# A fused adaLN block on one core: the expert stage adds the residuals and writes the output itself

## The chip, the cores and the metric

The kernel runs on one core of a Trainium2 chip. The metric is the device time of one execution in microseconds (us). Before the change three runs gave 1372.72, 1375.21 and 1375.29 us, so the median is 1375.21 us. Engine names: PE is TensorE, DVE is VectorE, ACT is ScalarE, POOL is GpSimd, SP is SyncE, which here only issues DMAs. A "q" behind a name (SPq) is the sequencer of that engine.

## The reference

The input is x of 32 batches x 256 tokens x 128 features. A modulation vector per batch gives six rows (sa, ca, ga, sb, cb, gb). Then:

```python
h = layernorm(x) * (1 + ca) + sa
x = x + ga * linear_attention(h)
h = layernorm(x) * (1 + cb) + sb
r = h + attention(rmsnorm(h))                # causal, 16 heads of 8
y = expert[argmax(gate(rmsnorm(r)))](rmsnorm(r))   # 4 experts, 128 -> 512 -> 128, relu, biases
x = x + gb * (r + y)
```

The last line is the one that the change moves. r is called the sum here (the residual sum of the second block), y is the expert's result, gb the gate, and the x of the last line the first result (the output of the first block).

## The kernel before, in words

Everything is float32, 128 rows (tokens) to a tile, 64 tiles in the order of the tokens. The kernel has five stages.

**Linear attention**, two batches a turn, leaves the first result in SBUF (`x_res`).

**Second attention** (from 441 us): a software pipeline over 32 batches. One turn of `body` issues eight slots, and in each slot the different engines work on batches that lie up to seven turns apart (NORM is four ahead, ROUTE three behind). The order of the work is written out by hand: every engine has its own `body` and waits on semaphores. `turns` runs the first turns unrolled, then a hardware loop of three batches a pass, then the last ones unrolled. At its end each batch has the sum in `r_res` (DVE, L1413), the normed row in `a2` with the token's number in column 128 (L1389, L1090), and DVE finds for each token a row in the region of its expert. POOL then writes the 128-row tiles of `a2` with an indirect DMA into those rows of `rows_dram` (L1105), 129 floats a row.

SP's queue in a turn: the modulation rows of a batch to come (L943), the three parts of the keys to DRAM (L936), the maxima out and in again (L951, L959), the stacked queries and keys back in (L969 to L972), and the three parts of the next queries (L936).

Before the first turn SP writes four spare tiles of filler rows to `rows_dram` (L920).

**Plan**: after the last batch POOL scatters four filler tiles that pad each region (L1112). DVE works out for each of 68 sorted tiles its first row and its expert into `table` (L1447 to L1467).

**Expert stage**: a pipeline over the 68 sorted tiles, four tiles to a pass of the loop. In turn i:

- SP (L982 to L988) waits for tile i-1's `to` copy, loads the row number of tile i+3 from `table` into a register (`row`, L911) and issues the load of its 128 rows (`xs`, four buffers).
- PE (L1716 to L1747) transposes tile i+1, then makes the output of tile i-2 (bias and four blocks of w2 against `hidT`), then the hidden layer of tile i (four bias matmuls, four blocks of w1). An f32 matmul is two instructions, so these are 8 of L1732 and 8 of L1745.
- ACT copies the transposed tile out of PSUM (L1231), copies the result of tile i-2 to `ys` (L1237) and applies relu (L1242).
- DVE (L1469 to L1489) loads the expert number of tile i+1 and copies that expert's w1 and b1 into place (L1475, L1476), copies the token numbers of tile i to `to` (L1482), loads the expert number of tile i-1 again and copies w2 and b2 (L1487, L1488). `to` of tile n waits until the write of tile n-4 has landed.
- POOL scatters `ys` of tile i-2 to the rows of its tokens in `y_dram` (L1121).

**Output stage**, 16 turns of two batches (L995 to L1013 on SP, L1494 to L1509 on DVE), starts when all of `y_dram` has landed. It loads y and the gate, and DVE adds the sum, multiplies by the gate and adds the first result, with three operations of 128x512. SP stores the result to `out`.

`wait(eng, name, n)` makes an engine wait until step `name` of tile or batch n is done, and `apart` is a semaphore increment that keeps two waits on separate instructions.

Of the kernel before, what the change touches and what calls it, by code (L numbers as in the profile page):

```python
# [15 lines left out]
P = 128  # L16
# [627 lines left out]
BATCH_TURNS = (-4, 6, 27, B + 2, B, 3, 3)  # L644
TILE_TURNS = (-3, 4, SORTED_TILES - 4, SORTED_TILES + 1, SORTED_TILES, 4, 2)
OUT_TURNS = (-2, 2, B // 2 - 2, B // 2, B // 2, 2, 2)


def feed_forward_constants(nc, ctx, a):
# [31 lines left out]
    filler = sb("filler", [P, D + 2 * NE])  # L681
# [36 lines left out]
def feed_forward(nc, out, x_res, ident, mhalf, rowmod_dram, constants):  # L718
# [21 lines left out]
    with ExitStack() as ctx:  # L740
# [5 lines left out]
        def sem(name):  # L746
# [48 lines left out]
        sqk = sb("sqk", [P, TB, D])  # L795
# [3 lines left out]
        a2 = [sb(f"a2_{n}", [P, TB, D + 1]) for n in range(3)]  # L799
# [28 lines left out]
        ys = [rt2[:, n // 2, n % 2 * D:(n % 2 + 1) * D] for n in range(4)]  # L828
        gat = [o_sb[:, 2 * n:2 * n + 2, :].rearrange("p b (t d) -> p b t d", t=TB) for n in range(2)]
        gate = [rt1[:, n, :].rearrange("p (b d) -> p b d", b=2) for n in range(2)]  # L830
        fin1, fin2, res = ([pexp[:, n, x * 2 * T:(x + 1) * 2 * T].rearrange("p (b t d) -> p b t d", b=2, t=TB)
                            for n in range(2)] for x in range(3))
        to = [sb(f"to{n}", [P, 1], U32) for n in range(4)]
# [12 lines left out]
        rows_dram = nc.dram_tensor("rows_dram", (NE * REGION + NE * P, D + 1), F32, kind="Internal").ap()  # L846
        y_dram = nc.dram_tensor("y_dram", (B * T + 2 * NE * P, D), F32, kind="Internal").ap()
# [68 lines left out]
        def _(sp):  # L916
# [22 lines left out]
            def body(i, on_):  # L939
# [859 lines left out]
```

## Time and profile before

| what | us |
|---|---|
| median of the three runs | 1375.21 |
| lowest and highest | 1372.72, 1375.29 |
| the profiled execution's own time | 1373.22 |
| its span, first to last instruction | 1371.0 |
| linear attention | 0 to 441 |
| second attention | 441 to 1148 |
| plan, until the first expert matmul | 1148 to 1159 |
| expert stage | 1159 to 1326 |
| output stage | 1326 to 1371 |
| PE busy | 1076.1 (78%) |
| DVE busy | 969.5 (71%) |
| POOL busy | 658.1 (48%) |
| ACT busy | 642.8 (47%) |

The span is what the trace covers. The profiled execution took 2.2 us more than its span, and 2.0 us less than the median of the runs. Busy time counts instructions that compute, not waits or DMA issues. The mean granted clock of PE over the span was 0.937 of full speed.

### The profile page before, as it was taken

The page shows a single profiled execution, that of the slowest core. Times are in us where ns is not written, and L with a number is a line of the kernel's source. Part 1 is how long each engine was busy: PE and PEld are TensorE (multiplying, and loading weights), DVE is VectorE, ACT ScalarE, POOL GpSimd, SP SyncE. Part 2 cuts the span into 40 slices and gives each one's busy share as a digit, 9 for nine tenths or more (in the row PEclk, how much of TensorE's full clock was granted, in tenths as well). Part 3 has the DMA queues.
Part 4 walks back from the last instruction along what each step waited for, and adds up shares of the span by engine and source line. Part 5 has one row for each costly group of instructions (what it writes and reads, how often), then busy time and mean ns, then how long its engine had stood idle before and what let it go on. Part 6 is the DMA issues. An engine that isn't in the chain of part 4 may idle for free.

```text
span 1371.0 us, 34018 instructions
## 1 busy us (share of the span) xinstructions
PE 1076.1 (78%) x9664; PEld 770.8 (56%) x9664; DVE 969.5 (71%) x2464; ACT 642.8 (47%) x1553; POOL 658.1 (48%) x1056
## 2 busy tenths in 40 slices
PE   3778888888875378888888888888888873999950
PEld 1456455454644246565566656666566552999950
DVE  2858788777874478887887877887887733555547
ACT  2433444545341236566565656656556551444420
POOL 0522222122222547677677777777676553344420
PEclk9889999999997589999999999999999995999985
DMA  7100000000000354434434434434443401221138
GB/s 215 37 5 5 8 4 8 4 8 4 4 8 4 74 113 105 94 90 101 93 91 95 102 85 92 104 89 92 99 96 87 82 11 30 56 57 54 57 89 245
DMA packets 112770, 92.43 MB, mean 67 GB/s; under 512 B 12739, under 2 KB 104547, under 8 KB 109318
## 3 DMA queue, kind: packets, MB, share of 16 engines
q1 hardware_dynamic: 108358, 82.75, 25.6%
q0 software_dynamic: 4352, 8.96, 2.0%
q8 instruction: 28, 0.46, 0.1%
q14 instruction: 32, 0.26, 0.1%
HBM read 51.44 MB, written 39.44 MB: 66 GB/s over the span
## 4 chain that ended last, share of the span: by engine, by line
PE 18%; issue 14%; POOL 12%; DVE 8%; DMA 7%; ACT 6%; SPq 1%; POOLq 1%; ACTq 1%; DVEq 0%
PE PS L1745 5%; PE PS L1732 5%; ACT pexp L1138 4%; DMA qs<-negmax_dram 3%; POOL rt L1058 3%; POOL rows_dram L1105 2%; POOL pexp L1036 2%; PE PS L1742 1%; DVE nm L1278 1%; ACT parts L1150 1%; PE PS L1534 1%; DMA rt<-rowmod_dram 1%; DMA o_sb<-y_dram 1%; PE PS L1557 1%; PE PS L1521 1%
## 5 line engine op out<-in xcount | busy, mean ns | idle before, releaser
L1278 DVE TENSOR_REDUCE nm<-PS 128x2 f32<-128x512 f32 (+1 forms) x384 | 255.6, 684 | 76.5 <-PE PS L1574 43.4
L1138 ACT ACTIVATE pexp<-PS 128x512 f32<-128x512 f32 x384 | 214.0, 592 | 115.5 <-PE PS L1534 71.6
L1036 POOL TENSOR_SCALAR_AFFINE_SELECT pexp<-pexp 128x512 f32<-128x512 f32 x256 | 164.0, 641 | 111.3 <-ACT pexp L1138 110.4
L1121 POOL DMA_INDIRECT y_dram<-rt,to x68 | 66.7, 980 | 103.4 <-ACT rt L1237 80.5
L1557 PE MATMUL PS<-pexp,v 128*32 128x256 f32 (+1 forms) x2048 | 110.4, 333 | 1.3 <-ACT o_sb L1144 0.9
L1582 PE MATMUL PS<-ks,qs 128*128 128x256 bf16 x512 | 99.4, 277 | 0.0
L1534 PE MATMUL PS<-qs,ks 128*128 128x256 bf16 x512 | 83.0, 278 | 12.3 <-DMA qs<-negmax_dram 11.0
L1577 PE MATMUL PS<-above_sb,ident_b 128*128 128x256 bf16 x256 | 71.7, 280 | 23.8 <-DVE nm L1278 20.7
L221 POOL TENSOR_SCALAR ln_ve<-ln_mv 128x4 f32<-128x4 f32 x16 | 3.7, 230 | 168.5 <-DVE ln_mv L367 168.5
L564 PE MATMUL PS<-qg_bd,kg 128*128 128x512 f32 x128 | 59.1, 604 | 26.9 <-DVE sg L429 25.1
L1557 PEld LDWEIGHTS PS<-pexp,v 128*32 128x32 f32 x2048 | 53.8, 109 | 45.3 <-issue 19.2
L1745 PE MATMUL PS<-pexp 128*128 128x128 f32 x544 | 76.7, 285 | 0.0
L1105 POOL DMA_INDIRECT rows_dram<-a,row_at x64 | 65.0, 1015 | 23.1 <-issue 19.8
L1732 PE MATMUL PS<-o_sb,pexp 128*128 128x128 f32 x544 | 75.2, 281 | 0.0
L237 POOL TENSOR_TENSOR x_res<-x_res,yg 128x512 f32 (+1 forms) x16 | 20.3, 1266 | 108.8 <-DVE yg L403 108.8
L1150 ACT ACTIVATE parts<-rt 128x256 bf16<-128x256 f32 x64 | 26.7, 416 | 97.6 <-POOL rt L1058 97.5
L1242 ACT ACTIVATE pexp<-PS 128x512 f32<-128x512 f32 x68 | 40.6, 597 | 59.6 <-PE PS L1745 45.3
L550 PE MATMUL PS<-wvg,hT 128*128 128x512 f32 x128 | 60.8, 619 | 9.7 <-DVE og L472 9.7
L1475 DVE COPY pexp<-w 128x512 f32 x68 | 32.7, 481 | 49.8 <-PE PS L1745 34.2
L1745 PEld LDWEIGHTS PS<-pexp 128*128 128x128 f32 x544 | 67.3, 195 | 0.0
L1732 PEld LDWEIGHTS PS<-o_sb,pexp 128*128 128x128 f32 x544 | 66.1, 192 | 0.4
L319 ACT ACTIVATE sq<-PS 128x1024 f32<-128x1024 f32 x16 | 16.4, 1025 | 103.9 <-PE PS L593 103.9
(235 smaller groups left out, 2901.4 us busy)
## 6 DMA issues: line engine op xcount, KB each, us to landing
parts_dram<-parts SPq DMA_DIRECT2D x64, 192.0 KB, 2.1
qs<-parts_dram SPq DMA_DIRECT2D x32, 384.0 KB
ks<-parts_dram SPq DMA_DIRECT2D x32, 384.0 KB
parts_dram<-parts SPq DMA_DIRECT2D x64, 128.0 KB, 1.8
pexp<-rows_dram SPq DMA_DIRECT2D x68, 64.5 KB, 1.8
mod_bc<-rowmod_dram SPq DMA_DIRECT2D x32, 128.0 KB
parts_dram<-parts SPq DMA_DIRECT2D x64, 64.0 KB, 1.5
o_sb<-y_dram SPq DMA_DIRECT2D x16, 256.0 KB, 3.8
```

Of the source, the lines that this page charges most:

```text
L550: pe.matmul(PS[:, 4 + j, :], hT[:, j * P:(j + 1) * P], wvg[:, :], start=True, stop=True)\
L1036: pool.affine_select(out=buf, in_=buf, compare_op=ALU.is_ge, fill=0.0, base=0, pattern=[[0, 4], [1, P]], channel_multiplier=-1).then_inc(S ...
L1105: pool.indirect_dma_start(rows_dram[:, :], bass.IndirectOffsetOnAxis(row_at[:, t:t + 1], 0), a2[s.par][:, t, :], None).then_inc(rows_out, 16)
L1121: pool.indirect_dma_start(y_dram[:, :], bass.IndirectOffsetOnAxis(to[n.c % 4][:, 0:1], 0), ys[n.c % 4][:, :], None).then_inc(y_out[n.c % 4 ...
L1138: act.activation(pexp[:, hg % 2, x * 512:(x + 1) * 512], PS[:, PB[g % 2], :], ACT.Exp, scale=float(MD) ** -0.5).then_inc(S["prob_ready"], 1)
L1278: dve.tensor_reduce(to, PS[:, XB[g % 2], :].rearrange("p (h k) -> p h k", h=heads), AX.X, ALU.max, negate=True)\
L1534: mm = pe.matmul(bank[:, c * T:(c + 1) * T], k[:, 4 * hg + 2 * x + c, 0:P], q[:, 4 * hg + 2 * x + c, :], start=True, stop=True)
L1557: mm = pe.matmul(PS[32 * c:32 * c + 32, OB, o], v1[s.par][:, kt, rd, e, c, :], pexp[:, hg % 2, pr], start=(kt == 0 and e == 0), stop=(kt = ...
L1577: pe.matmul(bank.rearrange("p (h k) -> p h k", h=2)[:, :, P:2 * P], ident_b[:, :], above[:, :].unsqueeze(1).broadcast_to([P, 2, P]), start ...
L1582: mm = pe.matmul(bank[:, c * T:(c + 1) * T], q[:, h, P:2 * P], k[:, h, :], start=False, stop=True, skip_group_check=True)
L1732: mm = pe.matmul(bank, hidT[n.par][:, m, :], w2_now[n.par][:, m, :], start=False, stop=(m == HT - 1))
L1745: mm = pe.matmul(PS[:, HB[n.par], m * P:(m + 1) * P], w1_now[n.par][:, m * P:(m + 1) * P], xsT[n.par][:, :], start=False, stop=True, skip_ ...
```

## The change

What it does, part by part:

- A row of `rows_dram` has 513 floats instead of 129: the normed row, the token number, then the sum, the gate and the first result (`ROW`, `RES`, `GB`, `XR`).
- `a2` has the same layout. DVE writes the sum into it (was: into `r_res`), after waiting for the row writes of three batches before. SP fills the gate and the first result with two more DMAs a batch. The row write on POOL waits for them too.
- The expert stage loads only the first 129 floats of a row as before, and SP issues a second load a tile, `rest`, of the other 384, with a row number loaded anew.
- DVE loads the expert number once a tile and copies w1, then b1 and b2 in one, then w2. It then adds the sum to the result in PSUM and multiplies by the gate. ACT's copy to `ys` is gone. POOL adds the first result, then scatters to `out` itself, and rows of fillers fall out by a bounds check.
- `y_dram` and the whole output stage are gone.
- The buffers of the expert stage lie in the now free query and key stacks. Junk outputs of ACT's squares and POOL's scaled rows go to buffers that exist anyway (`a1`, `a2`, `xn`).

```diff
+ROW = 4 * D + 1
+RES, GB, XR = D + 1, 2 * D + 1, 3 * D + 1
-OUT_TURNS = (-2, 2, B // 2 - 2, B // 2, B // 2, 2, 2)
...
-    filler = sb("filler", [P, D + 2 * NE])
+    filler = sb("filler", [P, ROW - 1 + 2 * NE])
-        a2 = [sb(f"a2_{n}", [P, TB, D + 1]) for n in range(3)]
+        a2 = [sb(f"a2_{n}", [P, TB, ROW]) for n in range(3)]
...
-        rows_dram = nc.dram_tensor("rows_dram", (NE * REGION + NE * P, D + 1), F32, kind="Internal").ap()
-        y_dram = nc.dram_tensor("y_dram", (B * T + 2 * NE * P, D), F32, kind="Internal").ap()
+        rows_dram = nc.dram_tensor("rows_dram", (NE * REGION + NE * P, ROW), F32, kind="Internal").ap()
+        out_rows = out.rearrange("b t d -> (b t) d")
...
-        LOAD, ROWS, HIDDEN, SECOND, OUTPUT, BACK = 3, 1, 0, -1, -2, -2
+        LOAD, ROWS, HIDDEN, REST, OUTPUT, BACK = 3, 1, 0, 0, -2, -2
...
@@ SP, second attention, behind the load of the key stack @@
+                if on_(LATE):
+                    s = i + LATE
+                    if not isinstance(s.n, int) or s.n > 2:
+                        sp.wait_ge(rows_out, 16 * TB * (s.n + -2))
+                    sp.dma_start(a2[s.par][:, :, GB:XR], rowmod_dram[bass.ds(s.n, 1), 3:4, :].broadcast_to([P, TB, D]))\
+                      .then_inc(gb_in[s.par], 16)
+                    sp.dma_start(a2[s.par][:, :, XR:ROW], x_res[:, bass.ts(s.n, TB), :]).then_inc(gb_in[s.par], 16)
...
@@ SP, expert stage @@
-                    sp.dma_start(xs[n.c % 4][:, :], rows_dram[bass.ds(at_row, P), :]).then_inc(tile_in[n.c % 4], 16)
+                    sp.dma_start(xs[n.c % 4][:, :], rows_dram[bass.ds(at_row, P), 0:D + 1]).then_inc(tile_in[n.c % 4], 16)
+                if on_(REST):
+                    n = i + REST
+                    rest_row = row(table[0:1, 0, bass.ds(n.n, 1)], mybir.EngineType.SP, NE * REGION + (NE - 1) * P)
+                    wait(sp, "ys_ready", n + -4)
+                    sp.dma_start(rest[n.c % 4], rows_dram[bass.ds(rest_row, P), RES:ROW]).then_inc(rest_in[n.c % 4], 16)
...
@@ POOL, row write of a batch @@
+                        wait(pool, "r_ready", s)
+                        pool.wait_ge(gb_in[s.par], 32 * (s.uses + 1))
...
@@ POOL, expert stage @@
+                    wait(pool, "gated_ready", n)
+                    if not isinstance(n.n, int) or n.n >= 4:
+                        pool.wait_ge(y_out[n.c % 4], 16 * (n.k + n.c // 4))
+                    apart(pool)
+                    pool.tensor_tensor(ys[n.c % 4], gated[n.c % 4], rest[n.c % 4][:, 2 * D:3 * D], ALU.add)\
+                        .then_inc(S["ys_ready"], 1)
                     wait(pool, "to_ready", n)
                     wait(pool, "ys_ready", n)
                     apart(pool)
-                    pool.indirect_dma_start(y_dram[:, :], bass.IndirectOffsetOnAxis(to[n.c % 4][:, 0:1], 0),
-                                            ys[n.c % 4][:, :], None).then_inc(y_out[n.c % 4], 16)
+                    pool.indirect_dma_start(out_rows, bass.IndirectOffsetOnAxis(to[n.c % 4][:, 0:1], 0), ys[n.c % 4], None,
+                                            bounds_check=B * T - 1, oob_is_err=False).then_inc(y_out[n.c % 4], 16)
...
@@ ACT, expert stage @@
-                    act.activation(ys[n.c % 4][:, :], PS[:, YB[n.par], 0:D], ACT.Copy).then_inc(S["ys_ready"], 1)
...
@@ DVE, second attention @@
-                        h = r_res[:, bass.ts(s.n, TB), :]
-                        dve.tensor_tensor(h, h, PS[:, RB, 0:T].rearrange("p (t d) -> p t d", t=TB), ALU.add)\
+                        if not isinstance(s.n, int) or s.n > 2:
+                            dve.wait_ge(rows_out, 16 * TB * (s.n + -2))
+                        dve.tensor_tensor(a2[s.par][:, :, RES:GB], r_res[:, bass.ts(s.n, TB), :], PS[:, RB, 0:T].rearrange("p (t d) -> p t d", t=TB), ALU.add)\
...
@@ DVE, expert stage @@
-                    dve.tensor_copy(b1_now[n.par][:, :], bias3[:, bass.ds(e_hid * HID, HID)]).then_inc(S["hidden_set"], 1)
+                    wait(dve, "y_mm", n + -4)
+                    dve.tensor_copy(b_now[n.c % 4], bias3[:, bass.ds(e_hid * (HID + D), HID + D)]).then_inc(S["hidden_set"], 1)
+                    dve.tensor_copy(w2_now[n.c % 4], w2[:, bass.ds(e_hid * HT, HT), :]).then_inc(S["output_set"], 1)
...
-                if on_(SECOND):
-                    n = i + SECOND
-                    e_out = row(table[0:1, 1, bass.ds(n.n, 1)], mybir.EngineType.DVE, NE - 1)
-                    wait(dve, "y_mm", n + -2)
-                    dve.tensor_copy(w2_now[n.par][:, :, :], w2[:, bass.ds(e_out * HT, HT), :]).then_inc(S["output_set"], 1)
-                    dve.tensor_copy(b2_now[n.par][:, :], bias3[:, bass.ds(e_out * D + NE * HID, D)])\
-                       .then_inc(S["output_set"], 1)
+                if on_(BACK):
+                    n = i + BACK
+                    wait(dve, "y_mm", n)
+                    dve.wait_ge(rest_in[n.c % 4], 16 * (n.k + n.c // 4 + 1))
+                    dve.tensor_tensor(prod[n.c % 4], PS[:, YB[n.par], 0:D], rest[n.c % 4][:, 0:D], ALU.add)\
+                       .then_inc(S["prod_ready"], 1)
+                    if not isinstance(n.n, int) or n.n >= 4:
+                        dve.wait_ge(y_out[n.c % 4], 16 * (n.k + n.c // 4))
+                    wait(dve, "prod_ready", n)
+                    dve.tensor_tensor(gated[n.c % 4], prod[n.c % 4], rest[n.c % 4][:, D:2 * D], ALU.mult)\
+                       .then_inc(S["gated_ready"], 1)
```

Further, the output matmuls of tile n on PE wait for `prod` of tile n-2 (was: `ys`), the copied biases and w2 have four buffers (were two), and `out_body` with its turns is taken out on SP and DVE.

## Rows read from the trace of the kernel before

**Rows 1.** Busy time by stretch: PE, PEld, DVE, ACT, POOL, clock, DMA share, GB/s

```profile
567.00:1127.00 560.00, 478.00 (x5022) 335.31 (x5026) 434.46 (x1197) 334.07 (x944) 392.45 (x725) 0.99 0.39 89
...
1200.00:1240.00 40.00, 40.00 (x380) 38.52 (x379) 23.03 (x86) 18.07 (x53) 17.15 (x18) 1.00 0.20 56
...
1326.00:1371.00 45.00, 0.00 (x0) 0.00 (x0) 32.95 (x48) 0.00 (x0) 0.00 (x0) 0.50 0.80 233
```

**Rows 2.** Timeline where the expert stage ends (start us, us, engine, line)

```profile
1323.63 0.96 POOL L1121 DMA_INDIRECT y_dram<-rt,to  x1 [0.30 <-issue]
1325.96 0.40 SPq L999 DMA_DIRECT2D o_sb<-y_dram  x1
```

**Rows 3.** Timeline of one tile's turn in the expert stage, DVE, and two later rows

```profile
1221.06 0.43 DVE L1475 COPY pexp<-w 128x512 f32 x1 [0.56 <-PE PS L1745]
1221.40 0.29 DVE L1476 COPY parts<-bias 96x512 bf16 x1
1221.62 0.13 DVE L1482 CAST to<-pexp 128x1 uint32<-128x1 f32 x1
...
1222.05 0.43 DVE L1487 COPY o_sb<-w2e 128x512 f32 x1 [0.30 <-PE PS L1732]
...
1223.49 0.52 DVE L1476 COPY parts<-bias 96x512 bf16 x1
...
1225.62 0.43 DVE L1475 COPY pexp<-w 128x512 f32 x1 [0.94 <-issue]
```

**Rows 4.** SP's queue in the expert stage: line views, unhindered issues, its wait

```profile
L913 SPq TENSOR_LOAD <-table x61: 263/268/305, 1165.6 to 1306.7; - x61
...
L988 SPq DMA_DIRECT2D pexp<-rows_dram x67: 332/333/374, 1157.0 to 1307.4; - x67
...
1157.00 0.37 SPq L988 DMA_DIRECT2D pexp<-rows_dram  x1
...
1158.15 0.35 SPq L988 DMA_DIRECT2D pexp<-rows_dram  x1
...
SPq L890 <- DVE to L1482: 64.7, 63, 1.9
```

**Rows 5.** Timeline of ACT and POOL, then groups of POOL by shape

```profile
1221.88 0.28 ACT L1237 ACTIVATE rt<-PS 128x128 f32<-128x128 f32 x1 [0.47 <-PE PS L1732]
1222.96 0.96 POOL L1121 DMA_INDIRECT y_dram<-rt,to  x1 [1.36 <-ACT rt L1237]
...
L1058 POOL TENSOR_TENSOR rt<-rt 128x256 f32<-128x256 f32 x64 | 46.6, 728 | 9.1 <-DVE rt L1295 6.6 <-issue 2.3
...
L1045 POOL TENSOR_TENSOR nparts<-nm,keep 128x32 bf16<-128x32 f32 x32 | 7.9, 246 | 5.2 <-DVE nm L1278 5.2
```

**Rows 6.** A group of DVE by shape: an add of PSUM and SBUF

```profile
L1413 DVE TENSOR_TENSOR r_res<-r_res,PS 128x256 f32<-128x256 f32 x11 | 4.5, 412 | 5.5 <-PE PS L1649 5.5
```

**Rows 7.** Timeline of the last expert tiles: PE

```profile
1320.09 0.22 PE L1730 MATMUL PS<-parts,one 96*128 96x128 bf16 x1 [1.05 <-issue]
...
1321.15 1.11 PE L1732 MATMUL PS<-o_sb,pexp 128*128 128x128 f32 x8
```

**Rows 8.** Timeline where the second attention starts: SP and POOL

```profile
448.61 1.78 SPq L920 DMA_DIRECT2D rows_dram<-filler  x4
...
454.77 0.72 POOL L1074 TENSOR_TENSOR xc<-xn,mod_bc 128x256 f32<-128x256 f32 x1 [4.19 <-DMA mod_bc<-rowmod_dram]
```

**Rows 9.** SP in one attention turn, and one stretch (columns of rows 1)

```profile
704.58 2.67 SPq L936 DMA_DIRECT2D parts_dram<-parts  x3
...
719.03 0.36 SPq L972 DMA_DIRECT2D ks<-parts_dram  x1
724.51 2.67 SPq L936 DMA_DIRECT2D parts_dram<-parts  x3
...
730.00:735.00 5.00, 4.16 (x52) 3.03 (x53) 2.76 (x8) 3.05 (x8) 3.78 (x9) 1.00 0.08 27
```

More of the change, by code:

```diff
@@ L827, in feed_forward @@
         xsT = [pexp[:, 0, 2 * HID + (2 + n) * D:2 * HID + (3 + n) * D] for n in range(2)]
[L828 to L833, printed above, removed]
+        rest = [free[1][:, n * 3 * D:(n + 1) * 3 * D] for n in range(4)]
+        prod = [free[2][:, n * D:(n + 1) * D] for n in range(4)]
+        gated = [free[2][:, (4 + n) * D:(5 + n) * D] for n in range(4)]
+        ys = [free[2][:, (8 + n) * D:(9 + n) * D] for n in range(4)]
+        to = [free[2][:, 12 * D + 8 * n:12 * D + 8 * n + 1].bitcast(U32) for n in range(4)]
         PS = ctx.enter_context(nc.psum_tensor("PS2", [P, 8, 512], F32))
@@ L851, in feed_forward @@
         mod_in = sem("mod_in")
-        gb_in = [sem("gb_in0"), sem("gb_in1")]
+        gb_in = [sem(f"gb_in{n}") for n in range(3)]
+        rest_in = [sem(f"rest_in{n}") for n in range(4)]
         rows_out = sem("rows_out")
@@ L920, in _ @@
                 sp.dma_start(rows_dram[NE * REGION + x * P:NE * REGION + (x + 1) * P, :],
-                             filler[:, NE + x:NE + x + D + 1]).then_inc(spare_out, 16)
+                             filler[:, NE + x:NE + x + ROW]).then_inc(spare_out, 16)
             def place_biases():
@@ L1112, in _ @@
                 pool.indirect_dma_start(rows_dram[:, :], bass.IndirectOffsetOnAxis(pad_at[:, e:e + 1], 0),
-                                        filler[:, e:e + D + 1], None).then_inc(pads_out, 16)
+                                        filler[:, e:e + ROW], None).then_inc(pads_out, 16)
             def tile_body(i, on_):
@@ L1364, in body @@
                         wait(dve, "f_rstd", s)
-                        wait(dve, "f_scaled", s + -1)
+                        wait(dve, "h_ready2", s + -1)
                         for t in range(TB):
@@ L1492, in _ @@
             turns(dve, tile_body, *TILE_TURNS)
-            def out_body(i, on_):
-                if on_(0):
-                    s = i
-                    old_r, old_x = (x[:, bass.ts(s.n, 2 * TB), :].rearrange("p (b t) d -> p b t d", b=2)
-                                    for x in (r_res, x_res))
-                    dve.wait_ge(gat_in[s.par], 16 * (s.uses + 1))
-                    dve.tensor_tensor(fin1[s.par], gat[s.par], old_r, ALU.add).then_inc(S["fin1_ready"], 1)
-                    dve.wait_ge(gb_in[s.par], 16 * (s.uses + 1))
-                    wait(dve, "fin1_ready", s)
-                    dve.tensor_tensor(fin2[s.par], fin1[s.par], gate[s.par].unsqueeze(2).broadcast_to([P, 2, TB, D]),
-                                      ALU.mult).then_inc(S["fin2_ready"], 1)
-                    if not isinstance(s.n, int) or s.n >= 2:
-                        dve.wait_ge(res_out[s.par], 16 * s.uses)
-                    wait(dve, "fin2_ready", s)
-                    dve.tensor_tensor(res[s.par], fin2[s.par], old_x, ALU.add).then_inc(S["res_ready"], 1)
-            turns(dve, out_body, *OUT_TURNS)
         @block.tensor
@@ L1726, in tile_body @@
                     wait(pe, "output_set", n)
-                    wait(pe, "ys_ready", n + -2)
+                    wait(pe, "prod_ready", n + -2)
                     apart(pe)
                     bank = PS[:, YB[n.par], 0:D]
-                    pe.matmul(bank, one3[:, :], b2_now[n.par][:, :], start=True, stop=False)
+                    pe.matmul(bank, one3[:, :], b2_now[n.c % 4], start=True, stop=False)
                     for m in range(HT):
-                        mm = pe.matmul(bank, hidT[n.par][:, m, :], w2_now[n.par][:, m, :], start=False, stop=(m == HT - 1))
+                        mm = pe.matmul(bank, hidT[n.par][:, m, :], w2_now[n.c % 4][:, m, :], start=False, stop=(m == HT - 1))
                     mm.then_inc(S["y_mm"], 1)
```

74 lines of the change are left out of this document (25 added, 49 removed).

## The prediction

> **What bounds the kernel now.** I read the share of busy time first (PE 78% of the span), then the chain of waits, which told me that each stage has its own limit, and so a table of busy time by stretch. It has three kinds of stretch [rows 1]. In the expert stage PE is busy 40.00 of 40 us. A tile's turn has 22 matmul instructions there (1 transpose, 1+8 output, 4+8 hidden), and 380 of them fill 40 us, so a turn takes 40.00 x 22 / 380 = 2.32 us. In the output stage PE and ACT do nothing for 45 us, DVE works 33 of them and the DMA engines move 233 GB/s. In the second attention PE is busy 85%, and the DMA engines 39%. Then I read the timeline of one expert turn, engine by engine [rows 3 to 5], since the change puts its work there.
>
> **The output stage goes.** Before, the last scatter starts at 1323.63 and has landed by 1325.96, so a scatter takes 2.33 us from start to landing; all that follows to 1371.0 is the output stage [rows 2]. After, the kernel ends with the last scatter, which comes later behind two new DVE operations and one of POOL. The last output matmuls end at 1321.15 + 1.11 = 1322.26 [rows 7]. Before them PE stood 1.05 us waiting for w2, copied late behind `to`; now w2 is copied two turns earlier, so they end at 1321.2, and those of the tile before at 1320.2. The new steps, which the trace does not show at this shape:
>
> - `prod` and `gated` on DVE, 128x128: below the 0.41 us that the same add takes for 128x256 [rows 6], above half of it. I take 0.29 each, nearer to the middle, as part of it is fixed.
> - POOL's add of 128x128: between 0.246 (128x32) and 0.728 (128x256) [rows 5]. On a line through both it is 0.46.
> - ACT's copy ended at 1222.16 and POOL's scatter started at 1222.96 [rows 5]. I keep this 0.80 us between `ys` and the scatter, now behind POOL's own add. The bounds check is in no row; I take 0, with 0 and 0.96 (a second scatter's worth) as ends.
>
> For the last tile but one: 1320.2 + 0.1 + 0.29 + 0.05 + 0.29 + 0.1 + 0.46 + 0.80 = 1322.3, scatter until 1323.25. POOL then adds the last tile (0.46), waits 0.80 and scatters at 1324.55, which lands at 1326.9. **The term is 1326.9 - 1371.0 = -44.1 us.**
>
> **The expert stage gets fuller.** PE's work is unchanged, so what counts is whether another resource needs more than 2.32 us a turn.
>
> - **SP.** It now issues two loads a turn, each with a row number of its own. Unhindered, two issues lie 1158.15 - 1157.00 = 1.15 us apart [rows 4], of which 0.27 is the number's load and 0.33 the DMA issue. From the other side: SP waits 64.7 us in 63 turns, 1.03 each, so it works 2.32 - 1.03 = 1.29, loop included. Two loads cost between 2 x 1.15 = 2.30 and 1.29 + 1.15 = 2.44. I take 2.40.
> - **DVE.** The sequence from w1 to w1: w1 to biases 0.34, biases to w2 0.25 (was 0.22 for 512 columns, now 640), w2 to `to` 0.34, `to` to `prod` 0.2, `prod` 0.29, 0.05, then `gated`. Behind its wait comes the load of the next expert number, which can't run ahead any more. From `to` to w2 this load costs 0.43, from w1 to w2 0.99 [rows 3]; I take 0.74. That is 2.21. The loop's branch makes one w1 in four start late (0.94 idle, not 0.56, so 0.1 a turn), and POOL's scatter stretches one bias copy in four from 0.29 to 0.52 (0.06). Sum 2.37.
> - **POOL.** 0.1 + 0.46 + 0.80 + 0.96 = 2.32. Before it had 1.36 us idle.
> - **A loop over two turns.** `to` of tile n waits for the write of tile n-4 and stands ahead of `prod` of tile n-2: 0.2 + 0.29 + 0.05 + 0.29 + 0.1 + 0.46 + 0.80 + 2.33 = 4.52, so 2.26 a turn.
>
> DVE's side of the trade: one number load and one copy go, two operations come. ACT's 0.28 us a tile was hidden beside PE and is worth nothing. So four resources stand within 0.1 us of PE, and the slowest is SP with 2.40; for their hindering one another I add 0.02. Some lag is absorbed once: a load is issued about 0.8 us after `to` (1.15 - 0.33) and lands within 2.33, while PE transposes that tile in the third turn from there, some 2.5 turns or 5.8 us after `to`. That leaves 2.7 us; I take 2.5. **The term is 64 x (2.42 - 2.32) - 2.5 = +3.9 us.**
>
> The bytes are no limit: a tile moves 64.5 + 192 + 64 KB in 2.4 us, 137 GB/s, where the output stage moves 233.
>
> POOL and DVE already hinder each other in the bias copy of 0.52 us. The Trainium skill (SBUF — State Buffer, SBUF: two separate sides) says why: they share one port pair as an exclusive lock, taken by a DVE operation in a fast mode or with two SBUF inputs and by any GpSimd operation, and the other blocks for the whole instruction. By that rule `gated` and POOL's add are two new parties to the lock; the rival with a pace of 2.6 is what it would give.
>
> **The edges of the second attention.** SP writes the four spare filler tiles of 128 x 513 floats where 129 were, 4 x 197 = 786 KB more, ahead of the first modulation rows, for which POOL waits 4.19 us [rows 8]. At 233 GB/s that is 3.4 us; between 0 (it fits into that wait) and 3.4. The issue of the four takes 1.78 us and overlaps their transfer, so I take **+1.9 us**. At the end, the last pad scatter carries 197 KB more, 0.85 us at 233 GB/s, all of it on the path to the first expert tile: **+0.9 us**.
>
> **Inside the second attention.** A batch moves more: gate and first result 2 x 131 KB, rows 2 x 197 KB, in all 655 KB or 2.8 us of the DMA engines, in a turn of 724.51 - 704.58 = 19.9 us [rows 9] with the engines 39% busy [rows 1]. The two loads are issued behind the key stack at 719.03, where SP then waits until 724.51 [rows 9]: two issues of 0.4 us fit. The row writes start in slot 6, ahead of a stretch with a DMA share of 0.08 [rows 9]. The added waits (row writes of three batches ago, the gate of two turns ago) are long over when they are reached; behind POOL's would queue the mask of the next scores, behind DVE's the maxima. DVE and ACT do the same operations at other addresses. Cost 0 at least, 2.8 a batch at most; I take 0.03 a batch, **+1.0 us**.
>
> **Sum**: -44.1 + 3.9 + 1.9 + 0.9 + 1.0 = -36.4 us. The profiled execution took 1373.2, so 1336.8; the median lies 2.0 us higher, so 1338.8. **I forecast 1339 us.**
>
> **The rivals.**
>
> - **PE keeps the pace.** If SP's second load costs 1.15 and loses its overheads, all four stay below 2.32 and the stage term is 0: 1339 - 3.9 = 1335. For it: each estimate is within 4% of the pace. Against: the loops share engines.
> - **DVE, POOL and SP pace the experts at 2.6 us**, through port waits, contended transfers (the landing of 2.33 growing by 0.6) or a bounds check of 0.3: 64 x 0.28 - 2.5 = 15.4, so 1350.5. For it: four near-ties. Against: POOL's add falls where DVE loads a number.
> - **The attention turns pay 0.3 us each**, from transfers that delay the maxima's round trip: 32 x 0.3 = 9.6 in place of 1.0, so 1348.
> - **Slower than before.** One mechanism: the 655 KB a batch stand ahead of the maxima's store and reload, for which PE waits before each batch's scores. Paid in full it is 32 x 2.8 = 90 us, so 1428; it decides from 1.1 us a batch on (32 x 1.13 = 36.4). Against it: the share of 0.08 in the stretch just ahead of that store.
> - **It does not do what it says.** "One expert number loaded a tile" is true of DVE, but SP now loads its row number twice, so the loads from `table` stay at three a tile. This is in the sum.
>
> - **SP's number loads pace the experts at over 3 us.** The loads from `table` take 0.27 us each, 0.31 at most in 61 turns [rows 4]. Slower than before needs a stage term of 40.3, so a turn of 2.32 + 42.8 / 64 = 2.99 us, and each load more than twice its row. At 3.1 us it is 1335 + 64 x 0.78 - 2.5 = 1382. Nothing in the rows speaks for it. The Trainium skill (DMA: Bandwidth & Descriptors, Latency and other measured facts) gives a tensor_load a floor of about 600 ns, with which SP's turn would be 2.40 + 0.66 = 3.06 us, an estimate from that page; the trace, with 0.27, disagrees.
>
> **How the numbers follow.** Forecast 0.46 (1336 to 1344), PE's pace 0.22, pace 2.6 0.18, attention 0.09, slower by traffic 0.04, slower by SP 0.01. What can be told from no change is about 0.2%, 2.7 us; only the last two cases end above 1378, so faster 0.94, same 0.01, slower 0.05. The lower bound is PE's pace with startup and plan hidden (1335 - 2.8 - 1.2 = 1331). The upper bound takes in the pace of 2.6 and half of the attention case beside it, 1356.
>
> **What would show it.** No instruction of the output stage, an end about 4 us behind PE's last matmul plus two scatters. In the expert stage: matmul count per 40 us near 364 (380 if PE keeps the pace, 338 at 2.6), SP's wait for `to` gone or nearly so, POOL idle under 0.1 us before its add, PE idle before the hidden or transposed tile. The first scaled rows 2 us later after the four filler stores. Attention turns of 20 us as before, and the wait of PE for the reloaded maxima unchanged. The prediction is wrong if the expert turn is above 2.6 us or an attention turn grows by over 0.3 us.

## The result, and the profile after

The changed kernel takes 1378.25 us (median of 15 runs, 1375.44 to 1382.66), the kernel before 1374.01 (15 runs, 1372.31 to 1378.34): a ratio of 1.0033, 95% interval 1.0021 to 1.0045. I had forecast 1339. The whole output stage is gone and the kernel is 0.3% slower; the interval leaves out 1. The profiled execution took 1377.98 us, its span 1376.1, 5.1 more than before.

Cut at four events that both traces show, the span falls into these pieces:

| piece | before | after | difference | forecast |
|---|---|---|---|---|
| to the first scaled rows on POOL [rows 8] | 454.77 | 460.92 | +6.2 | +1.9 |
| from there to the first expert load on SP [rows 4] | 702.2 | 717.1 | +14.9 | +1.9 |
| from there to the end of PE's last matmul [rows 7] | 165.3 | 184.6 | +19.4 | +2.8 |
| from there to the end | 48.7 | 13.4 | -35.3 | -43.0 |

The terms forecast for the last two pieces were +3.9 and -44.1. The second of them held 1.1 us by which PE's last matmul was to end earlier (1321.2, not 1322.26), and these belong to the piece ahead. Of the +6.2 in the first piece 0.8 us lie ahead of the first filler store (448.61 before, 449.41 after), where both kernels do the same.

The rows after that answer to these. First the timeline: POOL and SP at the start of the second attention and of the expert stage, PE's last matmuls, POOL's last scatter.

```profile
449.41 1.83 SPq L917 DMA_DIRECT2D rows_dram<-filler  x4
...
460.92 0.72 POOL L1066 TENSOR_TENSOR xn<-xn,mod_bc 128x256 f32<-128x256 f32 x1 [9.53 <-DMA mod_bc<-rowmod_dram]
...
1166.59 1.25 POOL L1106 DMA_INDIRECT rows_dram<-filler,pad_at  x1 [0.30 <-issue]
...
1178.06 3.67 SPq L992 DMA_DIRECT2D pexp<-rows_dram  x4
...
1361.57 1.11 PE L1717 MATMUL PS<-ks,pexp 128*128 128x128 f32 x8
...
1368.96 0.99 POOL L1121 DMA_INDIRECT out<-qs  x1 [0.86 <-issue]
```

11.5 us pass between the last pad scatter (1166.59) and the first load that waits for it; before they were 3.4 (1153.58 to 1157.00):

```profile
1153.58 0.96 POOL L1112 DMA_INDIRECT rows_dram<-filler,pad_at  x1 [0.30 <-issue]
```

The page's DMA issues (KB each, median us from issue to landing) say the same of both kinds of filler writes. After:

```profile
rows_dram<-filler SPq DMA_DIRECT2D x4, 256.5 KB, 7.5
...
rows_dram<-filler,pad_at POOLq DMA_INDIRECT x4, 8.3
```

and before:

```profile
rows_dram<-filler SPq DMA_DIRECT2D x4, 64.5 KB, 2.6
...
rows_dram<-filler,pad_at POOLq DMA_INDIRECT x4, 2.3
```

Next busy time by stretch [rows 1] after:

```profile
567.00:1127.00 560.00, 476.04 (x5022) 334.38 (x5022) 437.08 (x1198) 334.33 (x945) 389.63 (x722) 1.00 0.54 123
...
1200.00:1240.00 40.00, 37.45 (x333) 34.39 (x333) 24.52 (x91) 11.74 (x32) 23.28 (x30) 1.00 0.44 120
```

The inner attention did not change: 5022 matmuls in 560 us, as before, with the DMA share at 0.54 in place of 0.39. The expert turn did: 333 matmuls per 40 us are 40 x 22 / 333 = 2.64 us a tile, not 2.32. Over the 120 us from 1200 to 1320 it is 991 matmuls against 1123, so 2.66 us a tile against 2.35, and 64 x 0.31 = 20 us, about the +19.4 of the third piece. One turn of it, and SP's queue (after; SP's only wait of the stretch is below them, as total, times, longest):

```profile
1251.66 0.33 SPq L997 DMA_DIRECT2D qs<-rows_dram  x1
1252.96 0.33 SPq L992 DMA_DIRECT2D pexp<-rows_dram  x1
1254.06 0.33 SPq L997 DMA_DIRECT2D qs<-rows_dram  x1
1255.76 0.34 SPq L992 DMA_DIRECT2D pexp<-rows_dram  x1
...
1259.36 1.03 POOL L1121 DMA_INDIRECT out<-qs  x1 [0.86 <-issue]
1259.80 0.15 DVE L1480 CAST qs<-pexp 128x1 uint32<-128x1 f32 x1 [0.27 <-DMA out<-qs]
...
1262.12 0.99 POOL L1121 DMA_INDIRECT out<-qs  x1 [0.86 <-issue]
...
1262.47 0.15 DVE L1480 CAST qs<-pexp 128x1 uint32<-128x1 f32 x1 [0.25 <-DMA out<-qs]
```

```profile
SPq L888 <- DVE qs L1480: 0.7, 1, 0.7
```

SP waits once in 120 us, where it waited in 63 turns of the stage before [rows 4]: it is full. Two issues lie 1.1 to 1.3 us apart, and 1.7 where the loop's branch falls. DVE's copy of the token number (L1480) waits 0.25 us for the scatter of four tiles back, and stands 3.11 us behind its start (1259.36 to 1262.47); from the number of tile n to the scatter of tile n-2 it is 2.32 us (1259.80 to 1262.12). That loop spans two turns: (3.11 + 2.32) / 2 = 2.7 us in this place. The copy waits so in 19 of the 45 turns of the 120 us, 6.4 us in all.

### The profile page after: what moved, and what is told of

It is laid out like the page before. It is cut to its first block and busy times, and to the rows that moved or that the text cites. A ratio compares the mean times of both kernels' runs of the same rounds, so it can differ in the third digit from the quotient of the medians.

```text
span 1376.1 us, 34425 instructions
## 1 busy us (share of the span) xinstructions
PE 1087.1 (79%) x9664; PEld 774.1 (56%) x9664; DVE 958.7 (70%) x2484; ACT 624.4 (45%) x1485; POOL 695.3 (51%) x1124
## 3 DMA queue, kind: packets, MB, share of 16 engines
q0 software_dynamic: 7616, 22.07, 4.4%
## 5 line engine op out<-in xcount | busy, mean ns | idle before, releaser
L1121 POOL DMA_INDIRECT out<-qs x68 | 73.2, 1077 | 60.4 <-issue 57.8
L1519 PE MATMUL PS<-qs,ks 128*128 128x256 bf16 x512 | 82.9, 278 | 13.7 <-DMA qs<-negmax_dram 13.0
L1542 PEld LDWEIGHTS PS<-pexp,v 128*32 128x32 f32 x2048 | 53.8, 109 | 45.4 <-issue 19.4
L1717 PE MATMUL PS<-ks,pexp 128*128 128x128 f32 x544 | 75.3, 281 | 0.0
L1471 DVE COPY pexp<-w 128x512 f32 x68 | 29.3, 431 | 54.5 <-PE PS L1730 49.6
L1717 PEld LDWEIGHTS PS<-ks,pexp 128*128 128x128 f32 x544 | 66.0, 192 | 0.3
L1519 PEld LDWEIGHTS PS<-qs,ks 128*128 128x128 bf16 x512 | 40.5, 98 | 44.5 <-issue 20.0
```

Of the source, the lines that this page charges most:

```text
L1121: pool.indirect_dma_start(out_rows, bass.IndirectOffsetOnAxis(to[n.c % 4][:, 0:1], 0), ys[n.c % 4], None, bounds_check=B * T - 1, oob_is_e ...
L1519: mm = pe.matmul(bank[:, c * T:(c + 1) * T], k[:, 4 * hg + 2 * x + c, 0:P], q[:, 4 * hg + 2 * x + c, :], start=True, stop=True)
L1542: mm = pe.matmul(PS[32 * c:32 * c + 32, OB, o], v1[s.par][:, kt, rd, e, c, :], pexp[:, hg % 2, pr], start=(kt == 0 and e == 0), stop=(kt = ...
L1717: mm = pe.matmul(bank, hidT[n.par][:, m, :], w2_now[n.c % 4][:, m, :], start=False, stop=(m == HT - 1))
```

## The experiments

All ratios are to the kernel before, run beside; the changed kernel's is 1.0033.

**e1: the token number behind prod and gated.**

```
 if on_(BACK):     # moved ahead of HIDDEN
     prod, gated
 if on_(HIDDEN):
     wait for the write of n-4, copy the number
```

> In an expert turn DVE now copies a tile's token number behind prod and gated of the tile two turns older, not ahead of them; nothing else is changed. Theory (a loop over two turns: token number of tile n waits for the write of tile n-4, and stands ahead of prod of tile n-2, whose write it so delays; (2.3 us from number to scatter + 2.9 us from scatter to the released copy) / 2 = 2.6 us a turn): the loop is cut, the turn falls from 2.66 to DVE's own 2.4 or to 2.45, the kernel by 60 x 0.2 = 12 to 16 us. Rival (SP's two loads a turn or POOL's add and scatter fill the turn by themselves): no change, within 3 us. In the trace of the first case the matmuls per 40 us rise from 333 to over 355.

1376.69 us, 1.0013 [0.9995, 1.0030], which overlaps the changed kernel's interval. DVE waits for no scatter any more, but PE makes 334, 328 and 336 matmuls per 40 us (2.62 to 2.68 us a tile): the loop is cut and the turn stays. The rival held, on SP's side: SP waits 0.4 us in 120, and its loads now come late for PE (up to 0.3 us, 13 times).

**e2: the expert number loaded ahead of prod, the loop kept.**

```
-w1: load number, wait, copy      ...  copy token number, prod, gated
+copy token number, load number, prod, gated, w1: wait, copy
```

> DVE loads the number of the next expert between the token number and prod, where its sequencer waits anyhow, not behind gated; the order of its operations in the ring of turns stays (token number of n, then prod and gated of n-2, then w1). Theory (the two-turn loop sets the pace): DVE's idle time before w1 falls from 0.65 to 0.1-0.3 us and comes back as a longer wait of the token number for the write four tiles back; kernel within 4 us of the changed one. Rival (DVE's own chain of 2.65 us sets the pace, number load included): the turn falls by 0.3 us or more, the kernel by 15 to 20 us.

1404.03 us, 1.0227 [1.0209, 1.0246]; 287 matmuls per 40 us, 3.07 us a turn. Both theories missed: in its new place the load wasn't free either, DVE stood 0.84 us ahead of prod.

```profile
1241.20 0.15 DVE L1493 CAST qs<-pexp 128x1 uint32<-128x1 f32 x1
...
1242.19 0.29 DVE L1474 TENSOR_TENSOR qs<-PS,qs 128x128 f32<-128x128 f32 x1 [0.84 <-issue]
...
1247.35 0.15 DVE L1493 CAST qs<-pexp 128x1 uint32<-128x1 f32 x1 [0.86 <-DMA out<-qs]
```

It is the best evidence for the loop: 0.84 us more between the number and the scatter would make two turns of 2.64 into (2 x 2.64 + 0.84) / 2 = 3.06 each, and the number waited up to 1.7 us for the write. SP had 15.8 us to wait in the 120, so it was not what held this turn.

**e3: the filler stores one each in turns 27 to 30 of the attention**, the first four behind its loop (the turns run to 34).

> The four stores of filler tiles (262 KB each) leave SP's start of the second attention and go one each into the last four turns of it. Theory (they stand ahead of the first modulation rows on the same queue and hold the first scaled rows until 460.9 us in place of 454.8): the first scaled rows come by 455 or 456 us, the kernel is 4.5 to 5.5 us faster than the changed one, less what a 262 KB store costs a late turn (up to 1 us each). Rival (the shift at the start is lost in slack later): within 1.5 us of the changed kernel.

1370.57 us, 0.9977 [0.9964, 0.9990]: 7.7 us better than the changed kernel, more than expected; the first scaled rows come at 452.74. They now land in 5.1 us each by the median. Nothing later takes the gain back.

**e4, e5, e6, e9, e10, e13, e14: the length of a row.** Shorter rows leave out columns of x, so that their output lacks these; longer ones repeat the token number, and two small tables of the plan move to make room:

```
-ROW = 4 * D + 1
+ROW = 4 * D + 1 - CUT        # 2048, 1984, 2000, 2044 bytes: CUT = 1, 17, 13, 2
+ROW = 4 * D + NUM            # 2056, 2060, 2064 bytes: NUM = 2, 3, 4
```

> The last column of x is left out of the sorted rows (so out lacks x in its last column): a row has 512 numbers, 2048 bytes, and every row starts on a multiple of 2048, where it was 513, 2052 bytes, off any power of two. Nothing else is changed. Theory (row writes that begin and end inside a memory line land late: six scatters of 262 KB that were issued by 1166.6 us land at 1176.9, about 100 GB/s): they land by 1170, the kernel gains 5 to 8 us there, 1 to 3 us in DVE's waits for row writes in the last batches, and 2 to 4 us at the start. Rival (the bytes alone take that long): landing times as they were, kernel within 1.5 us of the changed one.

> The last 17 columns of x are left out of the sorted rows (out lacks x there): a row has 496 numbers, 1984 bytes or 31 x 64, so each begins and ends on a multiple of 64 bytes but not of 128, 256 or 512. Theory (what made the rows of 2052 bytes slow is that they begin and end inside a piece of 64 bytes): as fast as the rows of 2048 bytes, 1361 us, within 2.5 us. Rival (the start has to be on 512 bytes or more, or the power of two matters): over half of the 17 us comes back, 1369 us or more.

> The same with 13 columns of x left out: 500 numbers, 2000 bytes, which is 16 bytes more than the 1984 of the run beside it and 52 less than the changed kernel's, but no multiple of 64. Theory (pieces of 64 bytes): slow as with 2052 bytes, 1376 to 1379 us, over 10 us slower than with 1984. Rival (any row below 2048 bytes, or any multiple of 16, is fast): within 3 us of the run with 1984 bytes.

> The last two columns of x are left out of the sorted rows (out lacks x there): 511 numbers, 2044 bytes, which is below 2048 but a multiple of 4 only, as 2052 is. Theory (a row of over 2048 bytes is what lands late): fast as with 2048, 2000 and 1984 bytes, 1360 to 1365 us, filler stores landing in about 3 us. Rival (a row whose start is no multiple of 16 bytes lands late): slow as with 2052 bytes, 1375 to 1379 us, filler stores landing in over 6 us.

> The token number stands four times in a row, so that a row has 516 numbers, 2064 bytes, a multiple of 16 and above 2048; two small tables of the plan move to free space to make room. The result is the whole one. Theory (over 2048 bytes lands late): slow, 1375 to 1380 us, filler stores in over 6 us. Rival (multiples of 16 bytes are fast): 1361 to 1366 us, filler stores in about 3 us.

> The token number stands twice in a row: 514 numbers, 2056 bytes, a multiple of 8 and not of 16. If starts on 8 bytes are enough: filler stores land in about 3.3 us and the kernel takes 1361 to 1364 us. If only multiples of 16 are fast: 5 us or more for the fillers, 1364 us or more.

> The token number stands three times: 515 numbers, 2060 bytes, a multiple of 4 only, above 2048. Theory (multiples of 4 only are slow, and worse above 2048 bytes): filler stores in over 6 us, 1372 us or more. Rival (2052, which is 2048 and one number of 4 bytes over, is a case of its own): as with 2044 bytes, fillers in 5 us, 1363 to 1366 us.

| bytes | kernel us | ratio, interval | fillers, pads land in (us) | first expert load at | after the first filler store |
|---|---|---|---|---|---|
| 1984 | 1359.90 | 0.9882 [0.9852, 0.9912] | 2.9, 2.7 | 1158.76 | 710.8 |
| 2000 | 1364.21 | 0.9904 [0.9872, 0.9935] | 3.3, 2.9 | 1164.71 | 715.3 |
| 2044 | 1363.80 | 0.9930 [0.9904, 0.9956] | 5.0, 3.7 | 1166.67 | 714.3 |
| 2048 | 1361.27 | 0.9920 [0.9899, 0.9941] | 2.9, 2.7 | 1160.25 | 711.8 |
| **2052** | 1378.25 | 1.0033 [1.0021, 1.0045] | 7.5, 8.3 | 1178.06 | 728.7 |
| 2056 | 1366.79 | 0.9950 [0.9933, 0.9966] | 4.0, 3.6 | 1166.09 | 713.8 |
| 2060 | 1365.44 | 0.9931 [0.9914, 0.9947] | 3.8, 3.1 | 1166.39 | 714.1 |
| 2064 | 1362.17 | 0.9924 [0.9896, 0.9952] | 3.3, 3.0 | 1160.95 | 712.2 |

The last column is the fair one: in the profiled executions of 2044, 2056 and 2060 bytes the linear attention, which is the same in all, ended 3 to 4 us later at a lower granted clock (0.95, not 0.96), and the first filler store came at 452.3, not 448.0 to 449.4. The kernel before has 708.4 us there. The expert turn is 2.62 to 2.66 from 1200 to 1240 in all of them; the 11 to 21 us (by the ratios) come from ahead of it. Two lines of the pages (2064 bytes, then 2044):

```profile
rows_dram<-filler SPq DMA_DIRECT2D x4, 258.0 KB, 3.3
```

```profile
rows_dram<-filler SPq DMA_DIRECT2D x4, 255.5 KB, 5.0
```

One number of 4 bytes off the row (2048), or three more on it (2064), and the writes land in less than half the time. My rules fell one after the other: not pieces of 64 bytes (2000 is fast), not "over 2048" (2064 is fast), not "no multiple of 16" alone (2060 lands in 3.8). Of these eight lengths the multiples of 64 bytes land first, the other multiples of 16 near them, the rest later, and 2052 is alone at 7.5. Why, stays open. The number of packets is not it: POOL's queue moves 7616 with 2048, 2052, 2056, 2060 and 2064 bytes alike. The length sets the pitch of the rows in SBUF too, and no run parts the two. The Trainium skill (DMA: Bandwidth & Descriptors, How a descriptor splits into AXI transactions) lets a descriptor that does not start on a multiple of 256 bytes begin at the boundary below, and the bytes ahead of its start are fetched for nothing; for a row of 2 KB that is at most one part in eight, an estimate from that page. The 3.3 us of 2064 bytes against the 2.9 of 2048 are of that size, but rows of 1984 bytes, most of which start off such a boundary too, land in 2.9, and the 7.5 us of 2052 don't follow it.

**e7 and e8: the second load issued by ACT**, alone and with the late token number of e1.

```
 # SP:  REST taken out;  ACT, behind the relu:
+rest_row = row(table[...], Activation, ...)
+act.dma_start(rest[n.c % 4], rows_dram[bass.ds(rest_row, P), RES:ROW])
```

> The second load of an expert tile (gate, first result and sum) is issued by ACT behind its relu, with a row number loaded on ACT; SP issues one load a turn, as before the change. DVE's order stays that of the changed kernel, so the loop over two turns (token number of n waits for the write of n-4) is still there. Theory A (SP's two loads of 1.28 us each and the loop's branch, 2.65 us in all, set the turn of 2.65): the turn falls to 2.35-2.5 us, the kernel by 10 to 19 us. Theory B (the two-turn loop sets it): the turn stays above 2.6 and the kernel within 3 us of the changed one.

> Both at once: the second load on ACT, and the token number copied behind prod and gated. Theory (SP's issue time and the two-turn loop stand at about the same 2.65 us, so that either alone keeps the turn): now it falls to DVE's own chain, 2.4-2.45 us, and the kernel by 12 to 16 us against the changed one, more than with either edit alone. Rival (DVE or ACT is bound as well, since ACT's register load and DMA issue stand ahead of the copy that PE waits for): the turn stays above 2.55, the kernel gains less than 6 us.

e7: 1373.39 us, 0.9983 [0.9965, 1.0000], with 348 and 351 matmuls in the first two stretches of 40 us (2.52 us a tile) and 334 in the third (2.63):

```profile
1200.00:1240.00 40.00, 37.85 (x348) 35.42 (x347) 24.81 (x93) 13.54 (x32) 23.18 (x31) 1.00 0.44 123
...
1280.00:1320.00 40.00, 37.30 (x334) 34.20 (x334) 24.95 (x91) 13.15 (x31) 23.17 (x31) 1.00 0.45 124
```

SP waits 58.5 us of the 120 here, and the number still waits for the scatter, 4.9 us in 10 turns. e8: 1367.55 us, 0.9933 [0.9914, 0.9952]:

```profile
1200.00:1240.00 40.00, 39.38 (x367) 37.61 (x366) 24.64 (x95) 14.47 (x34) 25.48 (x33) 1.00 0.47 133
```

2.40 us a turn, and 2.46 and 2.55 in the next two stretches. So SP held the whole turn when the loop was gone, and the loop held it at 2.52 to 2.63 when SP was: by the ratios 2.7 us for the loop alone (not sure, the intervals overlap), 6.9 for SP alone, 13.7 for both.

**e11: rows of 2064 bytes, ACT's load, late number.**

> Rows of 2064 bytes, the second load of a tile issued by ACT, and the token number copied behind prod and gated, together. If rows of 2064 bytes are fast, the gains add up (14 us for the rows, 11 us for the expert stage): 1351 to 1355 us, faster than both kernels. If they are slow, 1366 to 1369 us, as with ACT's load and the late number alone.

1349.77 us, 0.9838 [0.9809, 0.9867]. The gains of e10 (1.1%) and e8 (1.0%) add up.

**e12: gate times r plus x made in the attention.**

```
+pool.tensor_tensor(a2[..XR:ROW], r_res[..], a2[..GB:XR], ALU.mult)
+pool.tensor_tensor(a2[..XR:ROW], a2[..XR:ROW], x_res[..], ALU.add)
 # expert tile, DVE: prod = y * gate;  ys = prod + sum;  POOL: scatter only
```

> Gate times r plus x is formed by POOL in the attention (two operations of 128x256 a batch, 0.73 us each), so a row carries x normed, number four times, gate and that sum: 388 numbers, 1552 bytes. An expert tile needs prod = y times gate and the sum, both on DVE, and POOL only scatters. Second load on ACT, number copied last. Theory (POOL's add, 0.86 us of waiting and the scatter, 2.3-2.4 us, is what keeps the expert turn at 2.4-2.5 once SP and the two-turn loop are out of the way): the turn falls to PE's 2.32-2.35, over 370 matmuls per 40 us, the last tiles come out 3 us sooner; with rows below 2048 bytes 1343 to 1352 us, if the attention pays under 0.1 us a batch for POOL's two operations. Rival (POOL's 1.46 us more in an attention turn of 19.9 us, of which it works 14.2 already, delay the masks that PE waits for): 0.3 us or more a batch, 10 us or more in all, 1355 us or more.

1374.73 us, 1.0016 [1.0000, 1.0032]. The rival: 4862 matmuls in the 560 us of the attention where there were 5022, 3.2%, and the first expert load at 1187.74. POOL had 5.9 us idle in a turn of 19.9, but with its two new operations some of DVE's got longer. Of that stretch's DVE groups (busy us, mean ns) here one that the edit leaves as it was, in the changed kernel and then in e12:

```profile
L1362 DVE TENSOR_SCALAR xn<-x_res,ln_mv,ln_rs 128x128 f32 x42 | 16.9, 441 | 0.0
...
L1369 DVE TENSOR_SCALAR xn<-x_res,ln_mv,ln_rs 128x128 f32 x42 | 26.6, 673 | 0.0
```

DVE is busy for 457 us of the 560 in place of 437, with fewer instructions. No run moved the two operations elsewhere, so how much of the loss this is stays open. And the expert turn was 2.44 to 2.59 with POOL only two thirds as busy, so POOL's add isn't all that holds it.

**e15 and e16: one load of the whole row** into eight buffers, then also expert numbers loaded in pairs.

```
-sp.dma_start(xs[n.c % 4][:, :], rows_dram[bass.ds(at_row, P), 0:D + 1])
+sp.dma_start(loaded[n.c % 8], rows_dram[bass.ds(at_row, P), :])
 # e16: every second turn
+experts[:] = [row(table[0:1, 1, bass.ds(n.n + x, 1)], ...) for x in range(2)]
```

> Rows of 2064 bytes; SP loads a tile's whole row block of 258 KB in one DMA into eight buffers (six of them the space of the row buffers of the attention), ACT issues nothing, the token number is copied behind prod and gated, and the loop of tiles has eight of them in a turn. Theory (ACT's register load and issue, 0.75 us ahead of each transposed copy, delay PE): the expert turn falls from 2.50 to 2.35-2.4 us, the kernel from 1350 to 1341-1346 us. Rival (DVE's own chain, with 0.87 us for the expert number ahead of w1, sets the turn): within 3 us of the run with ACT's load, 1347 to 1352 us.

> The same, with the expert numbers of two tiles loaded by DVE one right behind the other in every second turn, so that half of its stops for them fall away. Theory (DVE's chain sets the turn): 0.87 us less and 0.3 more in two turns, 0.2-0.3 us a turn, until PE's 2.32 is reached; 5 to 10 us below the run with one number a turn. Rival (PE already sets it): within 2 us of that run.

e15: 1354.27 us, 0.9848 [0.9832, 0.9865], not to be told from e11 by its ratio: taking the issue off ACT gained nothing. e16: 1365.28 us, 0.9940 [0.9923, 0.9957], 11 us worse, 330 matmuls per 40 us. Two numbers together stop DVE about as long as two apart, and in one piece; that this piece is what costs the 11 us is a reading, no run parts it:

```profile
1243.25 0.43 DVE L1472 COPY pexp<-w 128x512 f32 x1 [1.91 <-issue]
...
1245.08 0.43 DVE L1472 COPY pexp<-w 128x512 f32 x1 [0.17 <-issue]
```

**e17: SP loads behind the last scatters**, on e11.

```
+for x in range(2):
+    sp.dma_start(rest[x], rows_dram[0:P, RES:ROW]).then_inc(rest_in[x], 16)
+    sp.wait_ge(rest_in[x], ...)
```

> As the run with rows of 2064 bytes, ACT's loads and the late number, and behind the wait for the last scatters SP makes two loads of 192 KB more, one behind the other with a wait for each, which nobody uses: 4 to 5 us of added work at the very end of SP. Theory (POOL's drain, 7.17 us from its last scatter on, ends last and runs beside anything else): the kernel's time changes by under 1 us and its end stays about 7.3 us behind the start of POOL's drain. Rival (the 5 us are a closing of the kernel that comes after the last wait of any engine): 4 to 5 us slower, 1354 to 1355 us.

1350.94 us, 0.9842 [0.9810, 0.9874]; e11 had 0.9838. POOL and SP at its end (timeline), then POOL's drain (the line view: ns, start):

```profile
1338.79 0.99 POOL L1120 DMA_INDIRECT out<-qs  x1 [0.86 <-issue]
...
1341.00 2.77 SPq L1002 DMA_DIRECT2D qs<-rows_dram  x2
```

```profile
L742 POOLq DRAIN  x1: 7169/7169/7169, 1338.6 to 1338.6; - x1
```

SP takes up its first extra load 2.2 us behind the start of the last scatter, that scatter having landed, and both loads cost nothing: the kernel ends when the drain does, 1338.6 + 7.2 = 1345.8 of 1346.2. SP is through with them at 1345.8 too, so they just fit under the drain, and a closing of 5 us behind the last wait is ruled out. What the drain itself waits for, no run shows.

**e18: the token number as an integer**, on e15.

```
-dve.tensor_copy(to[n.c % 4][:, :], xs[n.c % 4][:, D:D + 1])
-IndirectOffsetOnAxis(to[n.c % 4][:, 0:1], 0)
+IndirectOffsetOnAxis(loaded[n.c % 8][:, D:D + 1].bitcast(U32), 0)
```

> As the run with one load a tile (rows of 2064 bytes), and the token number is written into the rows as an integer, so that the scatter takes its row numbers straight from the loaded rows: DVE's copy of the number (0.15 us, 0.2 from the operation before to it, and the wait for the write of four tiles back) is gone. Theory (DVE's chain sets the expert turn): 0.15 to 0.25 us less a turn, 2.3-2.35, over 365 matmuls per 40 us, the kernel 8 to 14 us faster, 1340 to 1346 us, the fastest of all. Rival (POOL's add, 0.86 us and scatter, with what DVE and POOL hold each other up, set it): within 3 us of 1354 us.

1349.17 us, 0.9825 [0.9793, 0.9857]: 3 us better than e15 by the ratios, which overlap, and not 8. PE keeps its own pace at first (2.27 us a tile) and then loses it (the same columns as [rows 1]; then a timeline of the later stretch):

```profile
1200.00:1240.00 40.00, 40.00 (x387) 39.54 (x386) 26.60 (x85) 13.78 (x36) 24.91 (x35) 1.00 0.49 138
...
1280.00:1320.00 40.00, 35.51 (x324) 33.28 (x323) 27.73 (x80) 11.80 (x30) 25.06 (x31) 1.00 0.45 124
```

```profile
1298.84 0.99 POOL L1117 DMA_INDIRECT out<-qs,a  x1 [0.86 <-DVE qs L1480]
...
1299.29 0.69 DVE L1469 COPY ks<-bias 96x640 bf16 x1
1299.86 0.76 POOL L1112 TENSOR_TENSOR qs<-qs,a 128x128 f32<-128x128 f32 x1
...
1299.91 0.40 DVE L1470 COPY ks<-w2e 128x512 f32 x1
...
1301.48 0.99 POOL L1117 DMA_INDIRECT out<-qs,a  x1 [0.86 <-DVE qs L1480]
```

The scatters lie 2.64 us apart here, made of POOL's add, 0.86 and 0.99, without a gap. In this stretch POOL's add takes 0.76 us and DVE's bias copy 0.69 to 0.76, where they take 0.45 and 0.32 apart. The bias copy runs beside POOL's scatter and ends 0.15 us behind it (1299.98 and 1299.83), and the add runs beside DVE's copy of w2. This is a reading of the trace; no run moved one of the two away. The Trainium skill (SBUF — State Buffer, SBUF: two separate sides) has the two engines lock one port pair for a whole instruction. The trace agrees in so far as both instructions get longer side by side; which engine held the pair when, its rows don't show.

## Why the prediction was wrong

The chances had put 0.94 on faster; it was slower. By its steps:

- **The output stage goes**: forecast -44.1, of which -43.0 behind PE's last matmul, measured -35.3. The parts were well sized: prod and gated 0.29 each as taken, POOL's add 0.45 (0.46), add to scatter 0.86 (0.80), landing 2.2 (2.33), the scatter with its bounds check 0.99 (0.96). Two things were left out. One is POOL's drain, about 4.9 us beyond the last landing (1368.96 + 2.2 = 1371.2 of 1376.1). Its row stood in the trace of before, where the output stage hid it:

```profile
L740 POOLq DRAIN  x1: 7401/7401/7401, 1323.2 to 1323.2; - x1
```

  and after:

```profile
L741 POOLq DRAIN  x1: 7171/7171/7171, 1368.7 to 1368.7; - x1
```

  The other 2.8 us: with no hidden tiles left PE finishes its last tiles faster than one in 2.35 us (1360.31 and 1361.57), and POOL, which needs 2.35 for each, ends two tiles behind. I had let it be one.
- **The expert stage gets fuller**: forecast +3.9, or +2.8 up to PE's last matmul, measured +19.4. The step that failed is "Two loads cost between 2.30 and 2.44. I take 2.40." The second load was priced at 1.15 from a stretch where the turns are written out [rows 4]; inside the loop the same text had given 1.29 a load. Twice that is 2.58, near the 2.64 found, and e1 shows that SP alone holds this. The two-turn loop, taken as 4.52 / 2 = 2.26, is at 2.5 to 2.7 too: from the scatter's start to the copy that it releases 3.11 us pass in the turn shown (3.79 and 2.36 at the end, 1355.81 to 1359.60 and 1358.50 to 1360.86), not 2.33, and the rest takes 2.32, not 2.19. POOL's 2.32 was near, it is 2.35 where POOL has no gap; DVE's 2.37 stands in no run by itself. e8 and e11, without SP and the loop, run at 2.40 to 2.45 at first and at 2.55 later, and what holds them there is not shown. The rival "pace of 2.6" had the pace and one of the reasons, the landing that grows by 0.6; SP's queue was not among them. The base was read from one stretch as well: before, the next two have 372 and 371 matmuls, 2.37 a turn, and e18 shows PE at 2.27, so 2.32 was not PE's own pace.
- **The edges, +2.8, and inside the attention, +1.0**: measured +21.1 together, 20.3 from the first filler store on. The bytes were priced rightly: with 2048-byte rows, which carry as much but for one number, the first scaled rows come at 454.75, no later than before, and the first load 3.3 us late. What failed is the assumption under "at 233 GB/s": that a row of 2052 bytes is written as fast as others. No case had it, and the range, whose upper end took in a pace of 2.6 and part of the attention, couldn't reach it. By the ratios of 2052 and 2064 bytes 15 of the 39 us missed are this.
- **Inside the attention**: right for the inner turns. 655 KB a batch cost nothing there (same matmuls in 560 us); the rival of 90 us by traffic is out. The 9.8 us that DVE waits for row writes fall but for 1.1 into the last batches, and go with the row length (2.3 us with 2048 bytes). That the added waits "are long over when they are reached" fails there.
- **It doesn't do what it says / SP's number loads**: as forecast, SP loads two numbers a tile. That each would cost more than twice its row was rightly taken for unlikely: the median is still 0.27 us. What was missed lies in the rest of a load's 1.29.

Together the pieces missed by 7.7 + 16.6 + 17.3 = 41.6, and 1377.98 - 1336.8 = 41.2.

## What to carry to other kernels

Before a stage is taken away, list what ran unseen under it: here a drain of 7.2 us stood in the trace and became the end of the kernel. Price one more DMA issue from the loop it goes into, not from turns that are written out, and where two bounds stand close together take both away before judging either. When the length of a DRAM row changes, read its time to landing off the page for the new length; padding 2052 bytes to 2064 gave back 1.1%.

With the three mends (2064 bytes, the second load off SP, the token number last) the change does what it was to do: 1349.8 us, 1.6% below the kernel before, and 1349.2 with one load and an integer number.

## What the runs showed of the hardware

- Four stores in a row of 128 rows of 2052 bytes landed in 7.5 us by the median, four scatters of them in 8.3; with the other seven lengths from 1984 to 2064 bytes it was 2.7 to 5.0.
- POOL's drain took 7.17 us in the changed kernel, 7.17 in e17, and 7.40 in the kernel before; it ran beside SP's loads, and before beside the output stage.
- Behind a number that DVE loaded its next operation started 0.67 to 1.16 us after the end of the one before (e2, 28.5 us in 33 turns), and behind two in a row after 1.91 (e16).
- With two more operations of 128x256 on POOL a batch, DVE's normalising of 128x128 took 0.67 us on average, not 0.44 (e12).
